# Cross-attention and mixture of experts on one core: the later pairs' normed rows go through two small places, loaded on ScalarE's queue

### Which function is being tuned?

```python
x = x + xattn(layernorm(x), ctx, Wq, Wk, Wv, Wp, bp)     # 4 heads folded in the reshape, softmax over 128
h = layernorm(x)
shared = swiglu(h @ sw1 + sb1) @ sw2 + sb2               # every token
probs  = softmax(h @ gate_w + gate_b); top 2 of 8 experts
routed = sum over the 2 of  p_e * (swiglu(h @ rw1[e] + rb1[e]) @ rw2[e] + rb2[e])
out = x + shared + routed
```

### What was edited?

`cx_rest` is given up, and with it the seven loads that SyncE issued one after the other ahead of the `yg` loads. `NEAR` falls from 9 to 8. Pairs 8 to 15 come through the two places of `cxT`: ScalarE issues the load of pair `s + 2` in its step `s`, right behind `c_high(s + 1)`, once `c_low(s)` has freed the place. Combining begins at step 7 instead of 8; the last two steps combine one pair each, where the last had two.

```diff
-    NEAR = EARLY + 4
+    NEAR = EARLY + 3
...
-            cx_rest = after_experts.enter_context(nc.sbuf_tensor("cx_rest", [P, PAIRS - NEAR, KC * BR], f32))
...
         def normed_of(q):
 
-            return cxT[:, slot(q)] if q < NEAR else cx_rest[:, q - NEAR]
-
-        combined = {8: (0, 1), 9: (2, 10), 10: (3, 11), 11: (4, 12), 12: (5, 13), 13: (6, 14), 14: (7, 15),
-                    15: (8, 9)}
+            return cxT[:, slot(q)]
+
+        combined = {7: (0, 1), 8: (2, 10), 9: (3, 11), 10: (4, 12), 11: (5, 13), 12: (6, 14), 13: (7, 15),
+                    14: (8,), 15: (9,)}
...
             sp.dma_start(sw2_whole[:], sw2[0].rearrange("(k p) c -> p k c", p=P)).then_inc(S["whole_loaded"], 16)
-            for q in range(NEAR, PAIRS):
-                sp.dma_start(cx_rest[:, q - NEAR], normed[q]).then_inc(c_rest_loaded[q >= NEAR + 2], 16)
...
             def c_high(q):
-                if q < NEAR:
-                    act.wait_ge(c_loaded[slot(q)], 16 * sum(slot(n) == slot(q) for n in range(q + 1)))
-                else:
-                    act.wait_ge(c_rest_loaded[q >= NEAR + 2], 16 * (2 if q < NEAR + 2 else PAIRS - NEAR - 2))
+                act.wait_ge(c_loaded[slot(q)], 16 * sum(slot(n) == slot(q) for n in range(q + 1)))
...
             def shared_step(s):
                 if EARLY < s < PAIRS - 1:
                     c_high(s + 1)
+                if NEAR - 2 <= s < PAIRS - 2:
+                    act.wait_ge(S["c_lo"], s + 1)
+                    act.dma_start(cxT[:, slot(s + 2)], normed[s + 2]).then_inc(c_loaded[slot(s + 2)], 16)
```

More of the change, by code:

```diff
@@ L274, in cross_attention_moe_kernel @@
         c_loaded = by_parity("c_loaded")
-        c_rest_loaded = by_parity("c_rest_loaded")
         def experts_of(eng, j):
```

### What did one profiled run look like?

How to read it: one execution, slowest core, us unless ns; L and a number is a source line. 1 busy time by engine, 2 the same in 40 slices (tenths; PEclk the granted TensorE clock), 3 DMA queues, 4 the chain that set the end, 5 groups by cost and what they waited for, 6 DMA issues and landing times.

```text
span 428.7 us, 11424 instructions
## 1 busy us (share of the span) xinstructions
PE 412.7 (96%) x2996; PEld 377.4 (88%) x2997; DVE 334.6 (78%) x1015; ACT 244.5 (57%) x575; POOL 224.9 (52%) x273
## 2 busy tenths in 40 slices
PE   4999999999999989989999999999999999999995
PEld 4899999999999989778888888888888888898994
DVE  3777898887888778749877777778777777577997
ACT  3577877777777864533445444444444544346662
POOL 8411566664566685901666666666666666810000
PEclk9999999999999999999999999999999999999999
DMA  8355766566564544614333333333333333379964
GB/s 257 113 161 182 207 212 203 179 209 204 166 203 129 192 163 144 182 51 155 100 102 107 110 103 111 110 99 98 98 98 98 111 110 109 103 254 388 386 235 148
DMA packets 48602, 68.52 MB, mean 160 GB/s; under 512 B 6597, under 2 KB 33615, under 8 KB 48440
## 3 DMA queue, kind: packets, MB, share of 16 engines
q1 hardware_dynamic: 40424, 48.77, 36.0%
q0 software_dynamic: 6480, 17.77, 12.2%
q10 hardware_dynamic: 1664, 1.58, 1.1%
HBM read 39.83 MB, written 28.26 MB: 159 GB/s over the span
## 4 chain that ended last, share of the span: by engine, by line
PE 76%; DVE 9%; DMA 4%; issue 4%; ACT 4%; POOL 1%; ACTq 1%; SPq 0%; DVEq 0%; POOLq 0%
PE bank L1376 63%; PE bank L1402 11%; DVE yg L1303 2%; DMA routed<-hb,dest_ring 2%; DVE hid_whole L1115 1%; DMA yg<-routed 1%; DVE yg L1311 1%; DVE xgl L1102 1%; DMA wstage<-in_L_xattn_Wq 1%; PE bank L1486 1%; POOL routed L659 1%; ACTq L390 1%; DVE yg L1291 1%; ACT yh L676 1%; ACT h_bias L676 1%
## 5 line engine op out<-in xcount | busy, mean ns | idle before, releaser
L653 POOL TENSOR_TENSOR yb<-yb,y_bias 128x256 f32<-128x256 f32 x68 | 48.8, 735 | 58.1 <-ACT yb L676 58.1
L659 POOL DMA_INDIRECT routed<-yb,dest_ring x70 | 68.8, 983 | 17.2 <-issue 11.5
L624 POOL DMA_INDIRECT sorted_x<-xn,slot_ring x64 | 63.4, 991 | 20.2 <-issue 17.2
L889 ACT ACTIVATE hb<-hb 128x256 f32<-128x256 f32 x71 | 29.4, 414 | 76.8 <-DVE hb L1331 76.8
L1376 PE MATMUL bank<-rw1h,xgl 128*128 x142 | 59.1, 416 | 0.2 <-issue 0.2
L1331 DVE TENSOR_TENSOR hb<-bank,h_bias 128x512 f32<-128x512 f32 x71 | 48.8, 690 | 12.7 <-PE bank L1376 11.8
L1376 PE MATMUL bank<-rw1h,xgh 128*128 x142 | 56.2, 396 | 0.0
L1376 PE MATMUL bank<-rw1l,xgh 128*128 x142 | 56.1, 395 | 0.0
L1376 PE MATMUL bank<-rw2h,hidl 128*128 x142 | 42.8, 302 | 0.7 <-issue 0.5
L1376 PE MATMUL bank<-rw2h,hidh 128*128 x142 | 39.9, 281 | 0.0
L1376 PE MATMUL bank<-rw2l,hidh 128*128 x142 | 39.8, 280 | 0.0
(11 more groups left out here) (225 smaller groups left out, 1317.9 us busy)
## 6 DMA issues: line engine op xcount, KB each, us to landing
xg<-sorted_x SPq DMA_DIRECT2D x71, 129.0 KB, 2.1
yg<-routed SPq DMA_DIRECT2D x16, 512.0 KB, 11.2
xr<-in_x SPq DMA_DIRECT2D x16, 256.0 KB, 2.8
wstage<-in_L_ffn_rw SPq DMA_DIRECT2D x16, 256.0 KB, 2.8
normed<-xn2T SPq DMA_DIRECT2D x16, 256.0 KB, 2.5
out<-yg SPq DMA_DIRECT2D x15, 256.0 KB, 3.0
cx<-in_ctx SPq DMA_DIRECT2D x14, 256.0 KB, 3.0
xg<-normed SPq DMA_DIRECT2D x9, 256.0 KB, 2.7
```

Of the source, the lines that this page charges most:

```text
L624: nc.gpsimd.indirect_dma_start(out=sorted_x, out_offset=bass.IndirectOffsetOnAxis(ap=slot_ring[:, q.mod(2), n:n + 1], axis=0), in_=xn2[:, ...
L653: nc.gpsimd.tensor_tensor(yb[:, j.mod(2), a, :], yb[:, j.mod(2), a, :], row_of(y_bias, experts[a]), ALU.add).then_inc(S["yb_biased"], 1)
L659: nc.gpsimd.indirect_dma_start(out=routed, out_offset=bass.IndirectOffsetOnAxis(ap=dest_ring[:, j.mod(4), a:a + 1], axis=0), in_=late_yb(j ...
L889: nc.scalar.activation(hb[:, a, 0:F], hb[:, a, 0:F], ACT.Silu).then_inc(gated[a], 1)
```

### How long did it take before?

| what | number |
|---|---|
| time, median of 3 | 428.52 us |
| profiled execution: its time, its span | 430.47 us, 428.7 us |
| PE (TensorE) busy | 412.7 us, 96% |
| DVE (VectorE) busy | 334.6 us, 78% |
| ACT (ScalarE) busy | 244.5 us, 57% |
| PE, DVE, ACT busy from 400.80 to 405.60 us | 4.80, 4.80, 3.06 us |
| the same from 381.00 to 386.00 us | 5.00, 2.28, 1.47 us |
| issue of the seven `cx_rest` loads | from 374.17 us, 3.98 us in all |
| issue of the sixteen `yg` loads | from 383.44 us, 15.58 us in all |

### What happened to the run time?

Change in run time: +0.65%.

The changed kernel takes 432.02 us (median of 14 executions, 430.23 to 433.9) against 429.1 us of the kernel before beside it (428.38 to 429.97): ratio 1.0065, 95% interval 1.0053 to 1.0078. It is slower by 0.65%, some 2.8 us. The profiled execution took 433.36 us with a span of 431.6 us, that of before 430.47 us with 428.7 us.

The account below looks back on a forecast made before the run. TensorE, busy 4.80 of 4.80 us, and VectorE were taken to bound the shared-pair steps. Gathered loads 5.0 us earlier were mostly spent on a 4.78 us combining step; the shorter end gave about 1.4 us: 428.5 to 427.1 us, range 426.1 to 430.0.

Parts of the forecast that it names:

- the term for these loads: ACT's own loads behind the routed blocks: 2.7 us each when nothing competes, with 4.2 us to land.
- this very way to be slower: Loads beside the gathered rows take 7.5 us; two or three pairs take 8.1 us instead of 4.8; time 436 us.
- all slower outcomes together: Every case in which the changed kernel is slower than before: chance 0.22, against faster 0.52 and within 0.3% 0.26.
- Earlier gathered rows: Last scatter into `routed` lands in 2.5 us; gathered loads start 5.0 us earlier, first group near 384.0 instead of 388.7.
- Combining a step earlier cost what the earlier rows gave: One VectorE step of 4.78 us moves behind the wait, putting the first common step back within some 0.3 us.
- The shorter end: Last step combines one pair instead of two; VectorE some 1.5 us less behind TensorE at the last result; gain about 1.4 us.
- No idle time to win on TensorE: In the shared-pair steps behind the routed blocks TensorE is busy 4.80 of 4.80 us, with next to no idle time.

### Why was the prediction wrong?

The forecast was 427.1 us, a gain of 1.4 us; the changed kernel took 432.02 us against 429.1 us, a loss of 2.8 us.

**The main cause: the normed loads, one in flight at a time, take longer than a step.** With only two places, ScalarE can issue a pair's load only when the load before has landed. Beside the gathered rows a load takes 5.8 to 6.7 us, while a step of TensorE without waits takes 4.84 us; so from pair 10 to pair 13 the hidden layers started 5.92, 5.80 and 5.87 us apart, and the profile loses 3.2 us there. Runs on the chip bear this out from two sides. With the combining put back to its old step, two places took 431.04 us (ratio 1.0064) and places of their own with loads three pairs ahead 428.46 us (0.9999): 0.65% for the loads, although in the latter they took 6.1 us in the DMA. And with the changed kernel left as it is but for the gathered rows held back (from the third group on, each group goes out only when ScalarE has copied the pair of its step, and SyncE's stores go between the groups), it took 429.6 us (1.0015), and the waits of TensorE at pairs 11 to 13 were gone.

The loads are not the whole loss, and its two parts do not simply add. Own places with loads three ahead, alone, gave back 0.28% of the 0.65% (430.31 us, 1.0037); the later combining, alone, gave back nothing that shows (1.0064); only both together gave back all of it. So the loads cost 0.65% beside the later combining and 0.28% beside the earlier one, and the earlier combining costs 0.38% once the loads have room. With the gathered rows held back it costs little or nothing: 429.6 us with the earlier combining, 428.92 us (1.0008) with the later one, and the intervals overlap. One link between the two parts is in the trace: step 7 combines now, so ScalarE waited there for the gathered rows and issued the load of pair 10 only at 385.79 us; with the combining put back it went out at 380.33 us, in a profile that reaches this stage 1.2 us earlier.

**The step that failed** was the term for these loads, which the forecast put at nothing: it took 2.7 us a load from a stretch where nothing competed, set that against 4.2 us of room, and added no wait. Beside the gathered rows they took 5.8 to 6.7 us, more than twice as long. The forecast named this very way to be slower, with 7.5 us a load and 436 us, but gave all slower outcomes together a chance of 0.22; the size lay between, some 5.9 us a pair for three pairs. The trace held the warning, and the forecast quoted it: other scatters landed in 2.5 us, the last one took 7.48 us beside seven queued loads (3.99 us without them). The room was also told wrongly: the next load does not wait for the copy's end, it goes out at its start, or earlier when the copy is still queued (with the gathered rows held back and the later combining, one was issued at 385.00 and used at 391.49). That helps only while no load is late; once one was, load followed load with no slack.

The Trainium skill, "DMA: Bandwidth & Descriptors", section "Queues, rings and completion order", says that SyncE and ScalarE each own a ring on the same 16 engines, and that an engine goes round between rings by whole packets. If a packet is one load's part on an engine, a load would by that rule wait for about one gathered load's share, 512 KB at the 385 GB/s of this stretch or 1.4 us, and land after 2.7 + 1.4 = 4.1 us (an estimate from that page's rule and these rows). That the queues share the engines agrees with the trace, where from 380 to 410 us SyncE's queue took 88.7% and ScalarE's 12.3% of the 16 engines' time; the size does not: 5.8 to 6.7 us were measured, and the measurement decides. Why they took still longer than this estimate, no run shows.

**Earlier gathered rows: right in direction, short in size.** Without the seven loads the last scatter was to land in 2.5 us and the first group near 384.0. It landed in 3.99 us, and the group at 385.56, 3.2 us earlier than before instead of some 5. VectorE needs 4.08 us from there to the end of the low rows of pair 9, so TensorE stood 1.79 us before that pair. Combining a step earlier cost what the earlier rows gave, as forecast, and a little more: TensorE was 1.6 us behind at pair 10 in this profile. The timed runs are less clear. With own places the earlier combining took 430.31 us and the later one 428.46, but two profiles of the former, both of executions below its median, show only that one wait of 1.5 to 1.6 us, which its shorter end pays back. Where the 1.9 us between the two medians goes stays open.

**The shorter end: right.** One pair instead of two in the last steps was to save 1.5 us behind TensorE; from the start of the last four matmuls to the end of the span it went from 5.6 to 3.8 us. With own places, where no load delays TensorE, it was 3.8 us too with one pair in the last step and 5.3 us with two. But TensorE had by then lost 4.7 us.

**No idle time to win on TensorE: right.** With no wait at all left in this stage, own places and later combining took 428.46 us, what the kernel before takes.

### What carries over to other kernels?

A load's time must be taken from a stretch as busy as the one it moves to; a trace in which company makes one transfer slow (here a scatter of 7.48 us, 3.99 us without the seven loads beside it) shows what that does. With two places and a copy that frees the way for the next load, the cost per item is the larger of the step and the loaded latency; ask what else will be in the DMA, and give loads another step of distance, or hold back the bulk transfers that are not needed yet. An engine that waits in order for one transfer also holds up the issue of the next: here a load that had gone out at 380.33 us without that wait went out at 385.79 us with it.

### What was not expected of the hardware?

A queue of its own did not protect a small load: 256 KB on ScalarE's queue took 5.8 to 6.7 us while SyncE's sixteen loads of 512 KB were queued and the DMA moved some 385 GB/s, and 3.2 us when the DMA was less busy (245 GB/s from 408 to 414 us). In 6.4 us at that rate 2.5 MB pass, ten times the load. ScalarE issues a DMA ahead of copies that are still queued on it: with the gathered rows held back and the later combining, the issue at 385.00 us stands in the program behind the copy that began at 386.65.
